# Fewer shared tiles ahead of the expert tiles, scales by four tiles, and output rows gathered between the last tiles

**Profiler page.** The page is one execution under the profiler, slowest core; times in us unless marked ns, Lnnn a source line. Parts: engine busy times, 40 slices in busy tenths (PEclk is TensorE's granted clock), DMA queues, the critical chain, the costliest instruction groups (busy, mean ns, idle before and its releaser), DMA issues.

```text
span 620.4 us, 10208 instructions
## 1 busy us (share of the span) xinstructions
PE 540.7 (87%) x3285; PEld 456.7 (74%) x3294; DVE 400.0 (64%) x786; ACT 287.0 (46%) x600; POOL 169.3 (27%) x315
## 2 busy tenths in 40 slices
PE   0898999997836688876599999999999999999995
PEld 0797989886732355554388899888998889988895
DVE  1788897975687999997554544565346653566335
ACT  2546465564414477987243334342343513424232
POOL 2504224140406888656650024000230001000000
PEclk9999999999697899999599999899999999999998
DMA  7663553435060101543451303321243220222101
GB/s 223 207 202 100 159 172 123 144 119 186 20 202 22 26 19 37 156 149 97 155 171 61 107 1 98 108 68 35 73 99 100 68 70 31 69 68 69 35 1 34
DMA packets 28156, 60.25 MB, mean 97 GB/s; under 512 B 4626, under 2 KB 15252, under 8 KB 27988
## 3 DMA queue, kind: packets, MB, share of 16 engines
q1 hardware_dynamic: 25252, 52.07, 26.6%
q0 software_dynamic: 2176, 5.52, 3.6%
q10 hardware_dynamic: 688, 2.16, 1.0%
HBM read 53.96 MB, written 5.78 MB: 96 GB/s over the span
## 4 chain that ended last, share of the span: by engine, by line
PE 69%; DVE 10%; POOL 9%; issue 6%; ACT 2%; SPq 1%; DMA 1%; DVEq 0%; ACTq 0%; POOLq 0%
PE bank L745 22%; PE bank L719 14%; PE bank L551 8%; PE bank L726 7%; PE bank L523 6%; POOL xg L1790 3%; PE bank L772 1%; SPq L319 1%; POOL mst L1815 1%; POOL gat L1848 1%; PE bank L496 1%; PE bank L755 1%; PE bank L715 1%; POOL mst L1821 1%; PE bank L473 1%
## 5 line engine op out<-in xcount | busy, mean ns | idle before, releaser
L1606 DVE SCALAR_TENSOR_TENSOR ring_lo<-bank,ring_hi 128x512 fp32r<-128x512 f32 (+1 forms) x128 | 71.2, 557 | 108.5 <-ACT ring_hi L1114 108.4
L1114 ACT ACTIVATE ring_hi<-bank 128x512 fp32r<-128x512 f32 (+1 forms) x128 | 62.8, 492 | 142.1 <-PE bank L719 74.0
L745 PE MATMUL bank<-ring_hi,sw 128*128 128x512 f32 x256 | 90.6, 394 | 0.3 <-issue 0.3
L719 PE MATMUL bank<-x_hi,sw 128*128 128x512 f32 x240 | 86.4, 404 | 0.0
L745 PEld LDWEIGHTS bank<-ring_hi,sw 128*128 128x128 f32 x256 | 48.5, 190 | 12.2 <-issue 1.1
L1553 DVE TENSOR_TENSOR tw_lo<-raw,tw_hi 128x1024 fp32r<-128x1024 f32 x32 | 39.1, 1223 | 22.8 <-ACT tw_hi L1091 22.8
L719 PEld LDWEIGHTS bank<-x_hi,sw 128*128 128x128 f32 x240 | 46.0, 192 | 10.6
L1853 POOL TENSOR_TENSOR xs<-gat,bias_b 128x1024 f32<-128x1024 f32 (+1 forms) x4 | 9.6, 2394 | 157.2 <-DVE gat L1488 157.2
L745 PE MATMUL bank<-ring_lo,sw 128*128 128x512 f32 x128 | 50.7, 396 | 0.0
L719 PE MATMUL bank<-x_lo,sw 128*128 128x512 f32 x120 | 48.2, 402 | 0.0
L1091 ACT CAST tw_hi<-raw 128x1024 fp32r<-128x1024 f32 x32 | 33.6, 1049 | 27.4 <-DMA raw<-in_wo 27.3
(11 more groups left out here) (289 smaller groups left out, 1443.9 us busy)
## 6 DMA issues: line engine op xcount, KB each, us to landing
raw<-in_wi SPq DMA_DIRECT2D x16, 512.0 KB, 3.7
raw<-in_wo SPq DMA_DIRECT2D x16, 512.0 KB, 4.3
w_raw<-in_gT SPq DMA_DIRECT2D x10, 512.0 KB, 4.4
w_odd<-in_gT SPq DMA_DIRECT2D x8, 512.0 KB, 4.7
raw<-in_sw SPq DMA_DIRECT2D x8, 512.0 KB, 3.9
b_raw<-in_b SPq DMA_DIRECT2D x7, 384.0 KB, 3.9
w_raw<-in_dT SPq DMA_DIRECT2D x5, 512.0 KB, 3.4
y_d<-ys SPq DMA_DIRECT2D x20, 128.0 KB, 1.7
```

The lines of the kernel that those rows point to most:

```text
L719: last = mm(out[:, :], w[:, k, fs], x[:, k, :], start=m == 0, stop=m == len(seq) - 1)
L745: last = mm(out, w[:, f, ms], x[:, columns(st)], start=opens and t == 0, stop=f == KF - 1 and t == 2, skip_group_check=True)
L1114: fn(ring[st % 3][0][:, c], bank[HB[st % 3]][:, c], ACT.Relu).then_inc(q.h4h, 1)
L1606: stt(lo[:, c], bank[HB[st % 3]][:, c], 0.0, hi[:, c].bitcast(F32), ALU.max, ALU.subtract).then_inc(q.h4l, 1)
```

**Old kernel.**

| what | before |
|---|---|
| time, median of 3 (lowest to highest) | 623.38 us (619.87 to 623.83) |
| the profiled execution's own time, and its span | 622.16 us, span 620.4 us |
| TensorE busy (matmul) | 540.7 us, 87% |
| VectorE busy | 400.0 us, 64% |
| ScalarE busy | 287.0 us, 46% |
| GpSimd busy | 169.3 us, 27% |
| granted TensorE clock, mean | 0.959 |

**Task.**

```python
x = x + moe(lora_ffn(x, ids))        # attn_ref and cond_ref of the source, 2048 rows of 256
x = x + fourier(three_nets(x, types)) # ffn_ref and cond2_ref of the source

def bitlinear(x, w):                  # rows quantized to 8 bits, weights to -1, 0, 1
    xn = x * rsqrt(mean(x * x) + 1e-8)
    scale = 127 / max(amax(abs(xn)), 1e-5)
    return (clip(round(xn * scale), -128, 127) / scale) @ weight_quant(w).T

def bit_mlp(x, gate_proj_w, down_proj_w):      # H = 256, I = 512
    gate, y = split(bitlinear(x, gate_proj_w), 2)
    return bitlinear(silu(gate) * y, down_proj_w)

def moe(x):                           # 8 experts, two per row, at most 320 rows each
    shared_out = bit_mlp(x, shared_gate_w, shared_down_w)
    for e in range(8):
        routed += w_keep[e][:, None] * bit_mlp(x, expert_gate_w[e], expert_down_w[e])
    return routed + shared_out

def three_nets(x, types):             # two shared nets, one net chosen by type, F = 1024
    s0, s1, eo = dense(x, swi[0], swo[0]), dense(x, swi[1], swo[1]), dense(x, wi[types], wo[types])
    w = softmax(relu(concat(eo[:, 0], s0[:, 0], s1[:, 0]) @ g1) @ g2)
    return eo * w[:, 0] + s0 * w[:, 1] + s1 * w[:, 2]

def fourier(x):                       # real part of ifft(fft(x) @ w), plus a bias
```

**Modification.** The order of the 36 tiles becomes four shared, twenty expert, twelve shared. GpSimd's chain serves four tiles at once, and two for the last two pairs (`CHUNKS`); rounding, turning and the second product of a tile come two to three tiles later, and the hidden rows have eight buffers, for which three small buffers move to space that is free in this stage. The 20 gathers of expert rows are issued five at a time ahead of the first four chains, and `tile_scales`, which reads what they bring, is placed by `SCALES`. The ternary weights of the last expert (`w_tern`) are made in the first three tiles, where tiles 4 to 6 had them. The gathers of output rows for the first part of the mix are issued in two halves, ahead of the last two chains, and its sums stand in the last iterations of the tile loop. Left out below are the lines that only put `chunk_done` in place of the count by pairs.

```diff
@@ -45,7 +45,7 @@
 W2C = 3 * R + D
 ROUND = 1.5 * 2.0 ** 23
 DUMP = NS
-NB = 6
+NB = 8
 def need(eng, sem, value):
@@ -78,6 +78,7 @@
     keep = Area(base)
     xs = keep.put("xs", [P, NT, D], F32)
     w_odd = Area(base).put("w_odd", [P, GW + DW], F32)
+    lent_at = keep.at
     x_hi = keep.put("x_hi", [P, KD, PR], F32R)
     x_lo = keep.put("x_lo", [P, KD, PR], F32R)
     id_f = keep.put("id_f", [P, P], F32)
@@ -178,11 +179,13 @@
     g_sb = r3.put("g_sb", [P, 2, I], F32)
     hf = r3.put("hf", [P, NB, I], F32)
     h_t = r3.put("h_t", [P, 2, KI, P], BF16)
-    h_ta = r3.put("h_ta", [P, KI, P], BF16)
-    h_tb = r3.put("h_tb", [P, KI, P], BF16)
     mst = r3.put("mst", [P, 10, NB], F32)
-    m_junk = r3.put("m_junk", [P, I], BF16)
     inv = r3.put("inv", [P, ST], U32)
+    lent = Area(lent_at)
+    h_ta = lent.put("h_ta", [P, KI, P], BF16)
+    h_tb = lent.put("h_tb", [P, KI, P], BF16)
+    m_junk = lent.put("m_junk", [P, I], BF16)
+    assert lent.at <= lent_at + KD * PR * 4
     ms_s = r3.put("ms_s", [P, NT], F32)
     ms_e = r3.put("ms_e", [P, ST], F32)
     top = Area(nc.sbuf_usable_end // 32 * 32 - 2 * 4096)
@@ -269,15 +272,21 @@
     UP = 2 * R + D
-    LATE = NT - TP
-    SEQ = [("shared", t) for t in range(LATE)] + [("expert", t) for t in range(ST)] + [("shared", t) for t in range(LATE, NT)]
+    FRONT = 4
+    SEQ = [("shared", t) for t in range(FRONT)] + [("expert", t) for t in range(ST)] + [("shared", t) for t in range(FRONT, NT)]
     G = len(SEQ)
     AT = {tile: g for g, tile in enumerate(SEQ)}
     PIECES = {AT["expert", 2 * n + 7]: n for n in range(6)}
-    PIECES.update({AT["expert", ST - 1] + 7 + n: 6 + n for n in range(2)})
-    GATHERS = (5, 3, 2, 2, 2, 1, 1, 1, 1, 2)
-    SCALES = {3: 0, 5: 1, 8: 2, 11: 3}
+    PIECES.update({AT["expert", ST - 1] + 10 + n: 6 + n for n in range(2)})
+    CHUNKS = (4,) + (4,) * 5 + (4, 4, 2, 2)
+    FIRST = [sum(CHUNKS[:c]) for c in range(len(CHUNKS))]
+    CHUNK_OF = [c for c, n in enumerate(CHUNKS) for _ in range(n)]
+    GATHERS = (5, 5, 5, 5)
+    SCALES = {0: (0,), 1: (1,), 3: (2,), 4: (3,)}
     LAST_Y = AT["expert", ST - 1] + 1
+
+    def chunk_done(g):
+        return 8 * CHUNK_OF[g] + 8 if g >= 0 else 0
     def is_split(g):
         kind, t = SEQ[g]
@@ -678,15 +687,15 @@
         pe.wait_ge(q.built2, 4)
         turn_rows(0)
         turn_rows(1)
-        for g in range(G + 6):
+        for g in range(G + 8):
             if 1 <= g < G - 1:
                 turn_rows(g + 1)
             if g < G:
                 gate_up(g)
-            if 0 <= g - 5 < G:
-                turn_hidden(g - 5)
-            if 0 <= g - 6 < G:
-                mlp_down(g - 6)
+            if 0 <= g - 7 < G:
+                turn_hidden(g - 7)
+            if 0 <= g - 8 < G:
+                mlp_down(g - 8)
         def turn_x(p):
             need(pe, q.f_ok, 2 * (p - 1))
...
@@ -1043,10 +1052,10 @@
                 s_high(PIECES[g] // 2, PIECES[g] % 2)
             if 0 <= g - 1 < G:
                 square(g - 1)
-            if 0 <= g - 6 < G and on_act(g - 6):
-                out_of(g - 6)
-            if 0 <= g - 5 < G:
-                hidden_turned(g - 5)
+            if 0 <= g - 8 < G and on_act(g - 8):
+                out_of(g - 8)
+            if 0 <= g - 7 < G:
+                hidden_turned(g - 7)
...
@@ -1461,23 +1470,6 @@
                 need(v, y_out[t % TE], 16 * (t // TE))
                 ts(ys[:, t % TE, :], bank[DN][:, 0:D], od, None, ALU.mult).then_inc(q.y_ok, 1)
-        rows_turned(0)
-        rows_turned(1)
-        for g in range(G + 6):
-            if 4 <= g < 4 + WC:
-                w_tern(E, 0, g - 4)
-            if g + 2 < G:
-                rows_turned(g + 2)
-            if 0 <= g - 6 < G and not on_act(g - 6):
-                out_of(g - 6)
-            if g < G:
-                hidden(g)
-            if 0 <= g - 3 < G:
-                hidden_round(g - 3)
-            if g in PIECES:
-                s_low(PIECES[g] // 2, PIECES[g] % 2)
-
-
         def combine(p, j):
             t = TP * p + j
@@ -1486,6 +1478,25 @@
             stt(row, gat[:, 2 * j, :], flat(wts[:, 0:1, ds(t, 1)]), row, ALU.mult, ALU.add).then_inc(q.comb, 1)
             v.wait_ge(q.comb, 2 * t + 1)
             stt(gat[:, 2 * j, :], gat[:, 2 * j + 1, :], flat(wts[:, 1:2, ds(t, 1)]), row, ALU.mult, ALU.add).then_inc(q.comb, 1)
+
+        rows_turned(0)
+        rows_turned(1)
+        for g in range(G + 8):
+            if 0 <= g < WC:
+                w_tern(E, 0, g - 0)
+            if g + 2 < G:
+                rows_turned(g + 2)
+            if 0 <= g - 8 < G and not on_act(g - 8):
+                out_of(g - 8)
+            if g < G:
+                hidden(g)
+            if 0 <= g - 6 < G:
+                hidden_round(g - 6)
+            if g in PIECES:
+                s_low(PIECES[g] // 2, PIECES[g] % 2)
+            if g >= G + 4:
+                combine(0, g - G - 4)
+
         def x4_low(p, b):
             v.wait_ge(q.x4h, 2 * p + b + 1)
@@ -1639,8 +1650,6 @@
             if pre:
                 x4_low(p + 1, 1)
-        for j in range(TP):
-            combine(0, j)
         x4_low(0, 0)
         x4_low(0, 1)
         mix(0, False, True)
@@ -1800,51 +1809,45 @@
                 tt(ms_e[:, rows].rearrange("p (t a) -> p t a", a=1), xg[:, rows, D:D + 2].bitcast(F32), tscale[:, rows, 0:1],
                    ALU.mult).then_inc(q.msg, 1)
-        def hidden_scales(k):
-
-
-            g, n = 2 * k, 8 * k
+        def hidden_scales(c):
+
+
+            g, w, n = FIRST[c], CHUNKS[c], 8 * c
             kind, t = SEQ[g]
-            assert SEQ[g + 1] == (kind, t + 1)
-            ssq, amax, var, r, am, m, rm, a_, od, ra = (mst[:, c, g % NB:g % NB + 2] for c in range(10))
-            by = wscale[:, 0, 1:2].broadcast_to([P, 2]) if kind == "shared" else tscale[:, t:t + 2, 1]
-            hold(q.hsq, g + 2)
-            hold(q.hmax, g + 2)
+            assert SEQ[g + w - 1] == (kind, t + w - 1) and g % NB + w <= NB
+            ssq, amax, var, r, am, m, rm, a_, od, ra = (mst[:, k, g % NB:g % NB + w] for k in range(10))
+            by = wscale[:, 0, 1:2].broadcast_to([P, w]) if kind == "shared" else tscale[:, t:t + w, 1]
+            hold(q.hsq, g + w)
+            hold(q.hmax, g + w)
             ts(var, ssq, 1.0 / I, 1e-8, ALU.mult, ALU.add).then_inc(q.mch, 1)
             hold(q.mch, n + 1)
-            tt(r, var, MHALF.broadcast_to([P, 2]), ALU.pow).then_inc(q.mch, 1)
+            tt(r, var, MHALF.broadcast_to([P, w]), ALU.pow).then_inc(q.mch, 1)
             hold(q.mch, n + 2)
             tt(am, amax, r, ALU.mult).then_inc(q.mch, 1)
             hold(q.mch, n + 3)
             ts(m, am, 1e-5, None, ALU.max).then_inc(q.mch, 1)
             hold(q.mch, n + 4)
-            tt(rm, m, MONE.broadcast_to([P, 2]), ALU.pow).then_inc(q.mch, 1)
+            tt(rm, m, MONE.broadcast_to([P, w]), ALU.pow).then_inc(q.mch, 1)
             hold(q.mch, n + 5)
             tt(ra, r, rm, ALU.mult).then_inc(q.mch, 1)
             hold(q.mch, n + 6)
-            hold(q.hr, g - NB + 2)
+            hold(q.hr, g - NB + w)
             ts(a_, ra, 127.0, None, ALU.mult).then_inc(q.mch, 1)
-            hold(q.y_ok, g - NB + 2)
+            hold(q.y_ok, g - NB + w)
             tt(od, m, by, ALU.mult).then_inc(q.mch, 1)
         hold(q.tsc, 5)
         tile_scales(None)
         hold(q.inv_ok, 1)
         hold(q.rows_ok, 1)
-        for k in range(G // 2):
-            if k < len(GATHERS):
-                gather(sum(GATHERS[:k]), GATHERS[k])
-            if k in SCALES:
-                tile_scales(SCALES[k])
-            hidden_scales(k)
-
-
-        def gather_rows(p):
+        def gather_places(p):
             hold(q.xt_ps, 2 * p)
             copy(gidx[:, :].rearrange("p (j k) -> p k j", k=2), slots[:, :, ds(TP * p, TP)]).then_inc(q.gix, 1)
             hold(q.gix, p + 1)
-            for n in range(2 * TP):
+
+        def gather_rows(p, first=0, count=2 * TP):
+            for n in range(first, first + count):
                 g.indirect_dma_start(gat[:, n, :], None, y_d, bass.IndirectOffsetOnAxis(ap=gidx[:, n:n + 1], axis=0)).then_inc(gath[n // 2], 16)
         def add_bias(p):
@@ -1853,15 +1856,28 @@
             tt(xs[:, ds(TP * p, TP), :], even, bias_b[:, :].rearrange("p (a d) -> p a d", a=1).broadcast_to([P, TP, D]),
                ALU.add).then_inc(q.xb, 1)
-        hold(q.y_ok, LAST_Y)
-        for k in range(TE):
-            hold(y_out[k], 16 * (E // 2))
-        gather_rows(0)
+        for c in range(len(CHUNKS)):
+            if c < len(GATHERS):
+                gather(sum(GATHERS[:c]), GATHERS[c])
+            for i in SCALES.get(c, ()):
+                tile_scales(i)
+            if c == len(CHUNKS) - 2:
+                hold(q.y_ok, LAST_Y)
+                for k in range(TE):
+                    hold(y_out[k], 16 * (E // 2))
+                gather_places(0)
+                gather_rows(0, 0, TP)
+            if c == len(CHUNKS) - 1:
```

(17 more changed lines are left out.)

**Estimate beforehand.** VectorE was taken to bound 190 to 300 us at about 2.33 us a tile; with front stalls tile 31 falls near 281 us and the mix opens near 311.5, 3 us later, itself unchanged: 627 us, range 619 to 633.

**Effect.** Change in run time: +6.7%.

| | before | after |
|---|---|---|
| median (lowest to highest) | 623.24 us (619.87 to 623.83, 4 runs) | 664.27 us (662.81 to 666.55, 4 runs) |
| profiled execution, its span | 622.16 us, 620.4 us | 664.13 us, 662.4 us |
| VectorE busy | 400.0 us, 64% | 401.8 us, 61% |
| GpSimd busy | 169.3 us, 27% | 151.3 us, 23% |
| granted TensorE clock, mean | 0.959 | 0.941 |

The ratio is 1.0671, 95% interval 1.0641 to 1.0700: 41.0 us slower by the medians. VectorE does the same work as before and GpSimd 18 us less; the time is idle time.

A forecast was written before the change was run, and what follows sets the result against it.

The forecast's parts named there:

- the pace: Tiles 9 to 35: VectorE, busy 19.16 of 20 us, sets the time at about 2.33 us a tile, weight pieces taken out.
- The front: First tiles, only four shared ahead of 20 gathers: VectorE stalls 2 us at tile 9, 4 to 5 us at tile 14.
- The power operation: GpSimd's scale chains: 0.76 us for two values; if it grows with width, chains of four give back another 1 to 4 us.
- The end: From tile 31 to the mix: square, three chains, eight gathers and last steps on GpSimd, some 30 us; before, 31 us.
- the gathers and chains queue on GpSimd and win little: Ahead of the mix: moving eight output gathers between the last scale chains wins little, since both queue on one engine.
- The mix itself stays: The mix, after the tiles: its own time was claimed unchanged, only its opening moving to near 311.5 us, 3 us later.

**Why the prediction was wrong.**

I predicted 627 us, within 1% of before as the likeliest case; it is 664.27 us, 41.0 us or 6.7% slower.

The step that failed is the pace. I took VectorE's 2.33 us a tile, read where it was busy 19.16 of 20 us, and carried it through the new schedule, which puts some 45 us between tile 14 and tile 31 (236 and 281 us). It took 63.0, from 250.7 to 313.7 us. The change moves the round from iteration g-3 to g-6 and TensorE's turn of the hidden rows from g-5 to g-7, so that round and turn stand one iteration apart where they stood two. The prediction has no term for these shifts and does not compare them with each other. With one iteration between them, VectorE's next iteration waits for TensorE, which waited for VectorE's last: round, turn, product, turn, copy, product, maximum, 3.4 to 3.8 us for most tiles, with VectorE idle 1.30 us or more ahead of the copy in 21 of the 36 (one of these waits, of 7.19 us, is for late rows) and no engine busy over 15.2 of 20 us (260 to 280 us).

This is the main cause, shown from both sides. With the round alone put one iteration earlier the changed kernel took 634.12 us, 30.2 us less. With the round alone put one iteration later the kernel before took 653.54 us, 30.6 us more than 622.9. Nothing else of the change is needed for three quarters of the loss. With the distance made two again from the other side, TensorE's turn and the outputs one iteration later, the changed kernel took 645.16 us, 19.1 less; ScalarE then waited 10.2 us for weight loads that stand behind the later stores. The Trainium skill's page "PSUM — Partial Sum Buffer", section "Engine vs sequencer instructions", states that VectorE's, ScalarE's and GpSimd's queues are strictly first in, first out, and that matmuls start and complete in program order; the trace agrees: the turn of the next input rows at 227.54 us came only behind the turn of the hidden rows that had waited for the round, though its own input had long been there. The page "Perfetto Trace Analysis" of the Trainium skill, section "Roofline", calls a kernel with both matmul and memory utilization low bound by latency, by stalls and dependencies; in the stretch from 260 to 280 us TensorE was busy 12.45 of 20 us at 99 GB/s, where it was 15.54 us at 155 GB/s before, which points the same way.

The front was the right mechanism with too small a size. I forecast 2 us of stall at tile 9, since the rows of expert tile 5 and their scale would come at about 216.5 us, and 4 to 5 us at tile 14, whose scale stands behind all 20 gathers, near 236 us. With the round put back, VectorE idled 6.05 us ahead of tile 7 and 4.44 us ahead of tile 14, with a wait of 1.55 us behind the first. Tile 0 to 14 took 12.8 us more than with twelve shared tiles in front (51.4 against 38.6); VectorE made two pieces of the mix's weights in that time, 1.2 us each, which otherwise come later, so the front cost some 10.4 us net where I had 6 to 7. That adds some 4 us to the forecast of 627; the 634.12 us with the round put back lie 1.1 us above my range. The rows of tile 9 came at 217.3 us, near the forecast, but I had put the first wait at the tile that needs them. TensorE turns input rows in order and VectorE copies them two tiles ahead, so missing rows of tile 9 stop tile 7. The scale for tile 14 was ready at 243.3 us, 7 us later than forecast: the prediction names the gathers and chains on GpSimd, but no waits of its own, and it idled 5.29 and 3.37 us ahead of the first two chains, for the tiles that these serve, with the next gathers behind them.

The power operation does grow with width, 1.10 us on the mean where it was 0.76, which adds some 0.7 us to a chain with its two power operations. It is not what the time went to: from 192 us to the mix the profile after has no wait of VectorE for GpSimd's scales.

The end was forecast as 30 us from tile 31 to the mix. It took 40.0, and 32.1 with the round put back: the ring accounts for 7.9 of the 10.0 us. In the drain a tile took 2.94 us, while the granted clock was 0.50 between 330 and 350 us, that is TensorE at 1.2 GHz for all of it, after it had been busy 1.21 of the 5 us from 325 us on. Four transposes took 1.11 us there, where they took 0.66 at 2.4 GHz. The low clock is not the ring's: the kernel before had 0.50 in its drain as well, from 300 to 305 us, and the one with the round put back from 315 to 320 us, after TensorE had been busy 1.91 of the 5 us from 290 and 1.62 of the 5 us from 310. That the gathers and chains queue on GpSimd and win little was right: with the round put back tile 31 to the mix took 32.1 us, before 30.0.

"The mix itself stays" was off by 3.5 us on the good side. Its first 10 us had a mean granted clock of 1.00 after the change and 0.76 before, and the mix took 308.7 us, before 312.2. TensorE had been busy 3.60 of the last 5 us ahead of the mix, before 2.07. The other kernels go with this: two whose first 10 us also had 1.00 took 308.3 and 309.0 us for the mix, one with 0.86 took 309.8, two with 0.78 and 0.73 took 312.0 and 312.6.

What stays open is how the last 11 us, those left with the round put back, split up. By its trace tile 0 to 14 took 12.5 us more than before, 10.1 net of two weight pieces that it made there and not later, and the mix gave 3.2 back. But with the order of the tiles and the gathers of output rows put back as well, the median was still 629.93 us, 7.7 more than the kernel before on that chip. Most of the 11 us by the medians thus stays with the chains of four, the deeper pipeline and the gathers in fives; the trace shows 4.1 us of it ahead of the mix, where the outputs come later. No run took one of these alone, and the trace is of that kernel's fastest execution, 625.09 us, so trace and medians do not give the same split.

**What to carry to other kernels.**

When a change shifts stages of a software pipeline, subtract the shifts of every pair of stages that hand work to and fro between two in-order engines, and compare with the distances before; the buffers may be deeper and one distance shorter all the same. An engine at 95% busy sets the pace only while no ring through it is longer than its own work: add up the ring once around. In this trace the closed ring showed as two frequent waits, 35 and 28 times, each engine on the other, with neither of them busy all the time. And when the order of the tiles changes, look which other work moves from one stretch to another before you compare stretches.

**What the runs showed of the hardware.**

The power operation on GpSimd took 0.71 us for 128x2 and 1.04 for 128x4 values: 0.33 us for two more columns. The chain of eight operations took 3.81 us for four tiles and 3.16 for two, so a chain of four is much cheaper than two of two. An indirect gather of 128 rows, where several stood in a row, mostly kept a period of 1.25 us (0.94 busy, 0.30 to the next issue) in the changed order as in the old.
